# Three products of a mixture-of-experts visit in another order: gate, down of the visit in front, up

**Trace summary.** One profiled execution on the slowest core, in us unless ns is written; L12 is line 12 of the kernel. 1 busy time (PEld: TensorE's weight loads), 2 busy tenths in 40 slices (PEclk: granted clock), 3 DMA queues, 4 the chain that ended last, 5 costly groups with the idle time before them and its releaser, 6 DMA issues.

```text
span 1335.3 us, 21895 instructions; the slowest of 8 cores (1331.5 to 1335.3 us)
## 1 busy us (share of the span) xinstructions
PE 1220.8 (91%) x7678; PEld 726.6 (54%) x7678; DVE 997.7 (75%) x2155; ACT 638.2 (48%) x884; POOL 288.8 (22%) x380
## 2 busy tenths in 40 slices
PE   6989899999999989999999889899999998898777
PEld 3444445544468765454444677555544457775336
DVE  5967797899746588969996465888899944674854
ACT  5578655454434436545544343465455434333232
POOL 1014111010213442110112235211010222351231
PEclk9988999999999999999999999999999999998798
DMA  5011100200002311020000023110210002222101
GB/s 136 1 40 36 49 25 17 64 15 11 25 1 72 89 54 40 10 64 16 17 9 25 24 83 84 33 39 12 56 26 9 9 25 87 64 63 58 39 1 52
DMA packets 56956, 52.86 MB, mean 40 GB/s; under 512 B 10992, under 2 KB 45968, under 8 KB 56848
## 3 DMA queue, kind: packets, MB, share of 16 engines
q1 hardware_dynamic: 56848, 51.45, 14.1%
HBM read 33.12 MB, written 0.13 MB: 25 GB/s over the span
## 4 chain that ended last, share of the span: by engine, by line
PE 51%; DVE 23%; issue 7%; ACT 7%; POOL 1%; DMA 0%; SPq 0%; DVEq 0%; ACTq 0%; POOLq 0%
PE banks L1227 12%; PE banks L1250 8%; PE banks L1274 6%; DVE unused L539 4%; PE banks L855 4%; PE banks L1307 3%; PE banks L809 3%; PE banks L789 3%; DVE earlier L537 3%; PE banks L864 3%; DVE prob_sum L961 2%; ACT probs L1151 2%; DVE x L1024 2%; PE banks L1746 1%; DVE swapped L488 1%
## 5 line engine op out<-in xcount | busy, mean ns | idle before, releaser
L1151 ACT ACTIVATE probs<-banks 128x768 f32<-128x768 f32 (+1 forms) x192 | 186.3, 970 | 216.4 <-PE banks L1227 200.2
L961 DVE TENSOR_TENSOR prob_sum<-prob_sum,probs 128x768 f32<-128x768 f32 (+1 forms) x192 | 201.6, 1050 | 51.3 <-POOL probs L1092 33.9
L1092 POOL TENSOR_SCALAR_AFFINE_SELECT probs<-probs 128x256 f32<-128x256 f32 x168 | 82.5, 504 | 582.6 <-ACT probs L1151 582.6
L1250 PE MATMUL banks<-probs,values 128*64 128x512 f32 (+3 forms) x960 | 186.9, 486 | 0.0
L537 DVE TENSOR_REDUCE earlier<-banks 128x1 f32<-128x512 f32 x192 | 123.1, 682 | 32.7 <-PE banks L809 32.2
L809 PE MATMUL banks<-kh,qh 64*128 64x512 f32 (+3 forms) x576 | 127.7, 392 | 17.3 <-DVE maxima L539 13.3
L1227 PE MATMUL banks<-qh,kh 64*128 64x512 f32 (+2 forms) x576 | 114.0, 407 | 19.4 <-ACT probs L1151 10.7
L1227 PEld LDWEIGHTS banks<-qh,kh 64*128 64x128 f32 x576 | 53.8, 184 | 116.7 <-issue 51.9
L809 PEld LDWEIGHTS banks<-kh,qh 64*128 64x128 f32 x576 | 61.7, 185 | 93.8 <-issue 52.2
L1016 DVE TENSOR_TENSOR probs<-banks,prob_sum 128x1024 f32<-128x1024 f32 x48 | 58.7, 1222 | 71.4 <-ACT prob_sum L1176 43.5
L539 DVE CUSTOM_DVE_ANT_0 unused<-banks,causal,earlier 128x128 bf16<-128x128 f32 (+1 forms) x192 | 97.6, 545 | 14.4 <-PE banks L809 12.5
(11 more groups left out here) (275 smaller groups left out, 2330.4 us busy)
## 6 DMA issues: line engine op xcount, KB each, us to landing
swapped<-raw SPq DMA_DIRECT2D x272, 64.0 KB, 2.0
wgu<-in_wg_dram SPq DMA_DIRECT2D x56, 128.0 KB, 2.2
wgu<-in_wu_dram SPq DMA_DIRECT2D x56, 128.0 KB, 2.3
wd<-in_wd_dram SPq DMA_DIRECT2D x56, 128.0 KB, 2.4
wq<-in_wq_pairs_dram SPq DMA_DIRECT2D x4, 512.0 KB, 3.8
wo<-in_wo_pairs_dram SPq DMA_DIRECT2D x4, 512.0 KB, 4.2
shift_row<-maxrow SPq DMA_DIRECT2D x104, 2.0 KB
mixed<-in_x_dram SPq DMA_DIRECT2D x2, 256.0 KB, 3.4
```

What stands on the lines that cost most here:

```text
L961: dve.tensor_tensor(to, to, m.probs[s % PROBS][:, :, column:column + HALF - q0], ALU.add).then_inc(m.now.s_add_v, 1)
L1092: pool.affine_select(out=part, in_=part, compare_op=ALU.is_ge, fill=0.0, base=0, pattern=[[0, 2], [1, P]], channel_multiplier=-1).then_inc ...
L1151: act.activation(to[:, :, q0:HALF], scores.rearrange("p (i q) -> p i q", i=2)[:, :, q0:HALF], ACT.Exp, scale=1.0 / math.sqrt(HD)).then_inc ...
L1250: mm = pe.matmul(heads[i * HD:(i + 1) * HD, q0:HALF], m.values[k_slot(kh)][:, (kt + x) % 4, g * HD:(g + 1) * HD], probs[:, i, column:colum ...
```

**Starting point.**

- time, median of 3 runs: 1341.82 us (1336.5 to 1440.11)
- the profiled execution's own time: 1337.05 us
- its span, slowest core: 1335.3 us (others from 1331.5)
- TensorE (PE) busy: 1220.8 us, 91%
- VectorE (DVE) busy: 997.7 us, 75%
- ScalarE (ACT) busy: 638.2 us, 48%
- down product L1307, x720: 89.2 us busy; 4.7 us idle before it, all for the weighing L1024
- gated product L1016, x48: 58.7 us busy, mean 1222 ns
- weighing L1024, x192: 53.9 us busy, mean 343 ns

**Task.**

```python
def _moe(x, wr, wg, wu, wd):           # x: 1024 x 128, 8 experts, FF = 256
    probs = jax.nn.softmax(x @ wr, axis=-1)
    topv, topi = jax.lax.top_k(probs, 2)
    topv = topv / jnp.sum(topv, axis=-1, keepdims=True)
    comb = jnp.sum(jax.nn.one_hot(topi, E) * topv[..., None], axis=-2)
    out = jnp.zeros_like(x)
    for e in range(E):
        h = jax.nn.silu(x @ wg[e]) * (x @ wu[e])
        out = out + comb[..., e:e + 1] * (h @ wd[e])
    return out
```

**Change tried.** On TensorE a visit's order goes from gate, up, down of the visit in front to gate, down of the visit in front, up; the slots of other work stay first, second and third. On VectorE the weighing of the visit in front goes from behind the gated product to ahead of it, in all visits but the second (`i == 1`), where it comes right behind it. The waits inside the helpers are as they were. The own-token layer behind these three has a program of its own and isn't touched.

```diff
@@ vector @@
             if i == 9:
                 normal(dve, m, group["next"], 0)
+            if i and i != 1:
+                weigh(i - 1)
             gated(i)
+            if i == 1:
+                weigh(i - 1)
             if i == 2:
                 vector_unit(dve, m, plan, place["output", 1, OUTPUT_PIECES - 1])
                 dve.wait_ge(m.now.s_unit, place["turn", 0, 0] + 1)
@@
             if i == 6:
                 picks[1].largest()
             coarse_next(i, 1)
-            if i:
-                weigh(i - 1)
             if i == 5:
                 picks[1].differences(plan)
@@ tensor @@
             if i == 0:
                 mix(STEP_COUNT - 1)
             beside(i, 0)
-            up(i)
-            beside(i, 1)
             if i:
                 down(i - 1)
+            beside(i, 1)
+            up(i)
             beside(i, 2)
```

**Effect.** New time over old: 1.0252, so slower.

The changed kernel takes 1372.47 us (median of 4 runs, 1370.79 to 1373.07) against 1339.94 us for the kernel before: a ratio of 1.0252, 95% interval 1.0239 to 1.0266, slower by some 33 us.

What follows compares the result with a forecast made beforehand. TensorE was taken as the bound where the change acts. Plain visits +6, late visits +11, returned waits -4 and layer ends -3 us sum to +10 us on about 1339: 1349 us, range 1334 to 1363.

Steps and rivals of the forecast that it cites:

- The waits for SiLU behind table loads stay as they are: Expert visits: TensorE's waits for SiLU behind ScalarE's table loads were taken as unchanged, so nothing was added to the sum.
- The late visits, +11 us: Late visits, VectorE full: coarse maxima wait for the gated product, the next coarse product for its bank; 1.5 us each.
- The plain visits, +6 us: Some 24 plain visits: gated product needs 1.6 us against 1.38 us of next gate product; about 0.25 us lost each.
- The waits that come back, -7 us: Down products no longer wait for an earlier weighing, about -4 us; weighing under the up product at layer ends, -3 us.
- The 19 us of idle time: Three stretches of expert visits: about 19 us of TensorE idle time in all could be won, mostly tied to table loads.

**Why the prediction was wrong.**

The prediction was 1349 us with a range of 1334 to 1363; the kernel took 1372.5. The direction was right. One step failed, one thing was left out of the sum, and one term came out near its size partly by luck.

**Main cause.** TensorE works through the same matmuls, but it now stands idle in a few visits of each layer for work of VectorE and ScalarE that used to be covered, and the clock falls to its lower level behind such gaps. On the slowest cores the span grew by 35.5 us: 17.6 us more idle time, 17.9 us more busy time with the same 7678 matmuls, at a mean clock of 0.954 for 0.967. With the old order put back in visits 2, 8, 13 and 14 alone, the time was 1343.5 us, 1.0028 of that before (0.9989 to 1.0067), and the time at the lower clock in the three layers' visits was 21 us, as before, and not 53.

**"The waits for SiLU behind table loads stay as they are": this step failed.** Behind the gated product of visits 2 and 8 the norm chains start (squares on VectorE, then logarithm and exponential on ScalarE), and SiLU of the next visit stands behind them and two table loads. In the old order one more down product follows that gated product on TensorE; in the new one it has already run. So TensorE comes 1.7 us earlier to the gate product that waits for SiLU. The chain also grew, from 8.0 to 9.2 us in the first layer of the slowest core, as the norm's squares (692 ns before, up to 1644 after) now fall beside GpSimd's weight splitting. On the slowest cores visit 3 went from 6.7 to 9.6 us, 1.0 of it idle before and 3.9 after; visit 9 went from 7.7 to 9.5 in the median. Putting visits 2 and 8 back won 18 us of the 33, about half of it by the clock, and took TensorE's wait for the norm's product from 9.1 to 0.4 us and the longest squares back to 698 ns or less. Visit 3 took 6.7 us again with visits 2, 3, 8 and 9 in the old order. Visit 9 stayed at 8.7 us there. Its norm chain was as long as before, but started 1.0 us later, behind operations of the router that took 3.2 us for 2.1, as two of them fell beside the weight splitting; this is read from the traces, and no run tested it.

**The clock was left out of the sum.** Visit 4 has no idle time before or after, but on the slowest core it followed the new gap of visit 3 at a clock of 0.65 and took 8.06 us for 5.44. In all, about half of the slowdown is the same work at the lower clock.

**The late visits, +11 us: the mechanism held, the size partly by luck.** I forecast that maxima behind the gated product keep the banks of the coarse products. They do: in visits 13 and 14 such waits are 2.8 us in each of the first two layers and 4.4 in the third. Visits 13 to 15 took 13.3 us more in the three layers, less the moved down product. But only 4.3 us of that are more idle time, as other waits of these visits went, and some 9 us come from 18 us at the lower clock, where before there were none. With nothing changed but those maxima taken ahead of the gated product, the kernel took 1353.8 us, 18 us less than the full change. Visits 13 to 15 then took 19.4 us in the first two layers, less than the 20.9 of before with the down product counted in, so this run also wins something that the change hadn't lost.

**The plain visits, +6 us: mechanism right, size too large.** A down product does wait for its gated product, but in the whole span six such waits are recorded, 4.1 us in all. Visits 5 to 8 together took 19.5 us before and 19.4 after: visit 6 loses the 0.3 us forecast and visit 8 loses 0.6, and visit 7 wins 1.0 us back, where the weighing no longer stands behind the router's operations.

**The waits that come back, -7 us: held.** The down products' 4.7 us of waits for the weighing are gone, and so are the 3.1 us that the scores at the three layer ends waited for it. They need the moved weighing: with the TensorE order changed and the weighing left in place the kernel took 1416.7 us, 40.4 us of it waits of down products for it.

Beside these terms, visits 3, 4 and 9 cost 18 us (6.3, 5.5 and 6.4 us in the three layers) that the sum doesn't hold at all. The comparison of the slowest cores has some chance in it: in the profiled execution the slowest core lies 7.8 us over the median of the eight, in the other three of the changed kernel 2.8 to 5.2. The 19 us of idle time that the prediction starts from come from windows of 75 to 78 us; over the whole visits of the three layers, 101 to 103 us each, it is 29.6 us. No term hangs on that.

**What to carry to other kernels.**

When an order on the bounding engine changes, count for each value that another engine hands on how much of the bounding engine's work lies between its last producer and its first reader, and do it for the longest chain that starts there (a norm, a table load), not for the short one of the plain iteration. An exchange that is even in the plain iteration can be put in per iteration: here no cost can be told from the kernel before in twelve visits (a ratio of 1.0028, 0.9989 to 1.0067), and nearly all of it lies in four. Look also at which operations of other engines come to lie beside each other. And a new idle gap on TensorE has to be priced with the clock behind it, which here about doubled it: 13.9 us more idle time and 15.9 us more busy time in the mean of the cores.

**What the runs showed of the hardware.**

The clock can fall after gaps that are small beside the kernel. In the visit behind a gap of 2.90 and one of 0.97 us the granted clock was 0.65, where before, with 1.0 us of idle time in all at the same place, it was 1.00. It does not fall behind each gap: on the slowest core, waits of 1.42 and 1.34 us for banks in visits 13 and 14 of the first layer gave a visit 14 of 9.5 us at a clock of 0.82 in the full change, and the same waits one of 8.0 us at 1.00 with visits 2 and 8 in the old order. Core 0 of the full change took 8.0 us at 1.00 with the same waits too. So a change in one place moved the median time of a visit that it didn't touch, by 1.4 us in the first layer and by none in the third.

The second is the squares of the norm on VectorE: 692 ns alone, 1574 to 1646 where they lay beside GpSimd's TENSOR_TENSOR, and 907 to 1052 where they lay beside it in part. A router operation of 128x32 elements went from 0.19 to 1.11 us in the same way. An exchange on TensorE moved the moment at which GpSimd splits an expert's weights, and with it a collision of two other engines from an operation off the chain to SiLU to one in it; with visits 2 and 8 back in the old order the squares took 698 ns or less on every core.
